# The residual added by TensorE as the first product of each stage's output, with the statistics read from PSUM, in an eight-stage transformer kernel

## The chip, the cores and the metric

The kernel runs on all 8 cores of one Trainium2 chip. Each core computes one of the eight sequences of the batch, with the same weights and without talking to the others. The metric is the device time of the slowest core in microseconds. An engine's busy time and its waits are read from one profiled execution.

## The reference, cut to what matters

x has 256 tokens of 256 features per core, all in fp32. Eight stages follow each other, and each adds its output to x:

```python
x = x + attention0(_layernorm(x))      # 16 heads, ALiBi mask
x = x + experts0(_layernorm(x))        # 16 experts of 176, 4 taken, and a shared one of 704
x = x + retention(_layernorm(x))       # 8 heads, short convolution, gated MLP
x = x + experts0(_layernorm(x))
x = x + slot_attention(_layernorm(x))  # 16 heads, 64 slots, gated
x = x + experts1(_layernorm(x))        # 8 experts of 176, 2 taken, and a shared one of 352
x = x + state_space(_layernorm(x))     # scan over 256 steps, 128 states
x = x + experts1(_layernorm(x))

def _layernorm(x, axis=-1, eps=1e-05):
    return (x - m) / jnp.sqrt(v + eps)   # m, v: mean and variance over the features
```

The retention stage returns h + y, where h is its own input plus its attention output, and y is the output of its MLP.

## The kernel before

Every stage is a block of its own (`l0_attention_block`, `ffn_block` four times, `retention_block`, `l1_attention_block`, `ssm_block`), in which the five engines each run a list written out by hand, with semaphores between them. The order of an engine's work is the order of the code. `program` runs the blocks one after the other; after each, `end_block` (L129 to L132) clears the block's semaphores and makes all engines meet at a barrier. No compute of a stage starts before all engines have finished the stage before; only the loads of the next stage's weights are issued ahead.

x lies in SBUF as `sh.x` (128 partitions, 2 token tiles of 256 features), its normalised form as `sh.xn`. A stage begins with TensorE transposing xn (`pe_features`, L177), then a filler product (`pe_stay_busy`, L185): a product of 128x512 through the identity whose result nobody reads, which keeps TensorE at work while other engines prepare. The trace shows a fp32 product as two records. The middle of a stage is its loop over heads, expert tiles or state pairs. Its output gathers in PSUM over all turns of that loop: `out` in the attention and expert blocks (`a_out`, `f_out` in the trace, named `a_out_bank` in the slot attention), `E` in the retention block (`rt_D`), `b_rows[0]` in the state-space block (`ss_b_rows`). The three products of `pe_three` (L163 to L165) make one product of higher precision out of split operands.

At a stage's end VectorE waits for the last output product and runs `dve_finish` (L150): it adds the PSUM output to x (L152), waits for that, takes the statistics of each tile (bn_stats, L138), aggregates them (L141), and adds eps (L143, `var_eps`). GpSimd raises that to -1/2 (`pool_rstd`, L158, `rstd`), and VectorE writes xn (L146). Meanwhile TensorE runs filler products (L185): four in the first attention, the retention and the state-space stage, three in the others and none in the last. ScalarE has no work at that time.

Before the loop that adds the down products, the retention block's VectorE adds hh, which is xn plus the attention output, to x (L1144). Its TensorE goes from the gate products (L987, banks A, B, C) straight to the three pairs of down products (L993), each of which waits for a factor that ScalarE (L1046) and VectorE (L1147) make. In the state-space block TensorE sums y through the identity (L1873), VectorE makes yT of it (L2120), and TensorE multiplies that by the output weights (L1893).

```python
chain.link(nc.vector.tensor_tensor(sh.x[:, :, :], sh.x[:, :, :], out, ALU.add))
dve_layer_norm(nc, sh, dve, chain, var_ready, rstd_ready)
```

## Time and profile before

| | us |
|---|---|
| median of 3 runs | 793.39 (793.11 to 797.45) |
| profiled execution, its own time | 795.48 |
| span of its slowest core (5) | 793.3 |
| spans of the eight cores | 775.7 to 793.3 |
| TensorE busy, of the span | 711.3 (90%) |
| VectorE | 617.2 (78%) |
| ScalarE | 449.9 (57%) |
| GpSimd | 388.5 (49%) |

The profile's shares are averages over eight stages of different kinds. What a change at a stage's end is worth has to be read there: which engine comes last to the barrier. The span runs from the first to the last instruction of a core; the execution's own time has the launch around it. TensorE's granted clock is given as a share of full speed (2.4 GHz).

### The profile page before, as it was taken

Reading aid. Unit: us, or ns where it says so; the run is one execution under the profiler, and the core shown is the slowest. Engines: PE = TensorE matmul, PEld = TensorE weight load, DVE = VectorE, ACT = ScalarE, POOL = GpSimd, SP = SyncE. Lnnn points to the kernel's source line nnn. Section 1 sums busy time; section 2 is a strip of 40 time slices with the busy share of each in tenths; the row PEclk is TensorE's granted clock in tenths of the full one; section 3 lists DMA queues with packets and bytes.
Section 4 is the critical chain, followed back from the end, with each engine's and each line's share of the span. In section 5 each row is a group of like instructions: output and inputs, shape, how many; then the busy total and the mean of one; then the engine's idle time right before and its main releaser. Section 6 shows DMA issues by size and latency. Waiting matters only on the chain. (4 is left out here: it accounts for less than half of the span.)

```text
span 793.3 us, 13467 instructions; the slowest of 8 cores (775.7 to 793.3 us)
## 1 busy us (share of the span) xinstructions
PE 711.3 (90%) x4466; PEld 608.4 (77%) x4466; DVE 617.2 (78%) x1201; ACT 449.9 (57%) x1124; POOL 388.5 (49%) x311
## 2 busy tenths in 40 slices
PE   5899979998998899988999998898489999999886
PEld 4788759995755899857989995784378778788685
DVE  3777669994422899858887885994799999999596
ACT  3655335552111555355656652546899999998342
POOL 2444134533111455264656642420289889898431
PEclk9999999998678788879999999999799999999999
DMA  6453015585000255801222320364423333331040
GB/s 194 159 155 107 2 40 162 163 261 184 0 1 0 81 178 150 266 3 34 68 78 90 111 100 1 101 187 144 111 81 105 97 105 101 102 103 54 20 141 14
DMA packets 30998, 80.45 MB, mean 101 GB/s; under 512 B 4449, under 2 KB 5857, under 8 KB 30578
## 3 DMA queue, kind: packets, MB, share of 16 engines
q1 hardware_dynamic: 30930, 79.60, 32.7%
q8 instruction: 36, 0.59, 0.3%
q14 instruction: 32, 0.26, 0.1%
HBM read 79.20 MB, written 0.39 MB: 100 GB/s over the span
## 5 line engine op out<-in xcount | busy, mean ns | idle before, releaser
L2002 POOL TENSOR_TENSOR ss_hc<-ss_state,ss_crow 128x1024 f32<-128x1024 f32 x64 | 149.0, 2354 | 46.7 <-DVE ss_state L2093 46.7
L170 POOL TENSOR_TENSOR f_gu_l<-ffn_inputs,f_gu_h 128x512 fp32r<-128x512 f32 x84 | 99.6, 1191 | 102.2 <-ACT f_gu_h L673 102.1
L2093 DVE TENSOR_TENSOR_SCAN ss_state<-ss_decay,ss_dbu 128x1024 f32<-128x1024 f32 x64 | 141.7, 2267 | 0.1
L1873 PE MATMUL ss_y<-ss_hc,ident 128*128 128x256 f32 x512 | 119.4, 384 | 7.0 <-DVE ss_rest L2032 6.0
L1873 PEld LDWEIGHTS ss_y<-ss_hc,ident 128*128 128x128 f32 x512 | 95.0, 192 | 19.2 <-issue 6.2
L1959 ACT ACTIVATE ss_decay<-ss_dt,ss_a_neg 128x256 f32<-128x256 f32 x256 | 106.1, 493 | 0.0
L163 PE MATMUL f_gu<-f_x_h,f_gu_h 128*128 128x256 f32 x280 | 82.0, 293 | 0.7 <-POOL f_gu_l L170 0.7
L164 PE MATMUL f_gu<-f_x_l,f_gu_h 128*128 128x256 f32 x280 | 81.3, 290 | 0.0
L165 PE MATMUL f_gu<-f_x_h,f_gu_l 128*128 128x256 f32 x280 | 81.1, 290 | 0.0
L170 POOL TENSOR_TENSOR a_w_l<-attn_inputs,a_w_h 128x512 fp32r<-128x512 f32 (+1 forms) x32 | 63.0, 1971 | 27.4 <-ACT a_w_h L1454 19.3
L673 ACT ACTIVATE f_gu_h<-ffn_inputs 128x512 fp32r<-128x512 f32 x84 | 51.3, 629 | 42.6 <-PEq L132 39.7
L1975 ACT ACTIVATE ss_scaled_u<-ss_uT,ss_bT 128x256 f32<-128x256 f32 x160 | 67.6, 492 | 0.0
L163 PE MATMUL f_out<-f_down_h,f_hidden_h 128*128 128x256 f32 x168 | 55.3, 329 | 5.2 <-DVE f_hidden_l L756 3.5
L679 ACT ACTIVATE f_act_g<-f_gu 128x256 f32<-128x256 f32 x70 | 26.8, 384 | 57.6 <-PE f_gu L165 57.4
L163 PEld LDWEIGHTS f_gu<-f_x_h,f_gu_h 128*128 128x128 f32 x280 | 56.4, 202 | 1.1 <-POOL f_gu_l L170 0.9
L756 DVE TENSOR_TENSOR f_hidden_l<-f_hidden,f_hidden_h 128x256 fp32r<-128x256 f32 x84 | 56.7, 675 | 0.6
L164 PEld LDWEIGHTS f_gu<-f_x_l,f_gu_h 128*128 128x128 f32 x280 | 56.5, 202 | 0.0
L165 PEld LDWEIGHTS f_gu<-f_x_h,f_gu_l 128*128 128x128 f32 x280 | 56.4, 201 | 0.0
L685 ACT ACTIVATE f_hidden_h<-f_hidden 128x256 fp32r<-128x256 f32 x84 | 35.0, 417 | 35.0 <-DVE f_hidden L742 34.2
L749 DVE CAST f_down_h<-ffn_inputs 128x256 fp32r<-128x256 f32 x84 | 51.9, 618 | 0.0
L1850 PE MATMUL ss_dbu<-ident,ss_scaled_u 128*128 128x128 f32 x320 | 42.5, 276 | 10.2 <-DVE ss_state L2093 9.8
L1850 PEld LDWEIGHTS ss_dbu<-ident,ss_scaled_u 128*128 128x128 f32 x320 | 35.9, 142 | 17.9 <-issue 11.1
(382 smaller groups left out, 1907.6 us busy)
## 6 DMA issues: line engine op xcount, KB each, us to landing
ffn_inputs<-in_f_w SPq DMA_DIRECT2D x84, 384.0 KB, 3.6
ss_crow<-ss_c_rows SPq DMA_DIRECT2D x64, 256.0 KB, 3.1
attn_inputs<-in_a_w SPq DMA_DIRECT2D x16, 640.0 KB, 4.3
attn_inputs<-in_a_w SPq DMA_DIRECT2D x16, 512.0 KB, 4.2
ffn_inputs<-in_f_hot SPq DMA_DIRECT2D x2, 896.0 KB, 11.0
attn_inputs<-in_rt_wqkvg SPq DMA_DIRECT2D x1, 1024.0 KB
attn_inputs<-in_rt_decay SPq DMA_DIRECT2D x1, 1024.0 KB, 11.7
ffn_inputs<-in_f_hot SPq DMA_DIRECT2D x2, 448.0 KB, 9.0
```

The lines of the kernel that those rows point to most:

```text
L163: nc.tensor.matmul(bank, highs[0], highs[1], start=start, stop=False, **kw)
L164: nc.tensor.matmul(bank, highs[0], lows[1], start=False, stop=False, **kw)
L165: return nc.tensor.matmul(bank, lows[0], highs[1], start=False, stop=stop, **kw)
L170: return nc.gpsimd.tensor_tensor(low, value, high.bitcast(F32), ALU.subtract)
L749: nc.vector.tensor_copy(down_h[:, t % DOWN, :], w[:, t % RING, GU:GU + D]).then_inc(down_high, 1)
L756: nc.vector.tensor_tensor(hidden_l[:, t % HIDDEN, :], hidden[:, t % HIDDEN, :], hidden_h[:, t % HIDDEN, :].bitcast(F32), ALU.subtract).the ...
L1850: last = nc.tensor.transpose(dbu[k % SLOTS][:, i, kc, half * P:(half + 1) * P], scaled_u[:, turns(k) % 2, i, half, kc * P:(kc + 1) * P], s ...
L1873: last = nc.tensor.matmul(y[:, m, :], sh.ident[:, :], hc[:, k % DEEP, i, m, :], start=k == 0 and i == 0 and m == 0, stop=k == PAIRS - 1 an ...
L1959: last = nc.scalar.activation(decay[:, k % DEEP, i, m, :], dt[:, m, :], ACT.Exp, scale=a_neg[:, m, 2 * k + i:2 * k + i + 1])
L1975: last = nc.scalar.activation(scaled_u[:, turns(k) % 2, i, half, :], uT[:, half, :], ACT.Copy, scale=bT[:, half, 2 * k + i:2 * k + i + 1])
L2002: nc.gpsimd.tensor_tensor(hc[:, i, 0:n, :, :], state[:, i, 0:n, :, :], crow[:, k % CROWS, 0:n, :].rearrange("p (i a) t -> p i a t", a=1).b ...
L2093: nc.vector.tensor_tensor_scan(state[:, i, :, :, :].rearrange("p i k t -> p (i k t)"), decay[:, i, :, :, :].rearrange("p i k t -> p (i k t)"),
```

## The change

The residual no longer goes over VectorE. TensorE adds x into the PSUM bank of the output, as a product of x with the identity that is the first of the bank's sum (`pe_residual`); the later output products only lose their start flag. In the attention and expert blocks this product stands in place of the filler product at the stage's start. In the state-space block it is new, between the last sums of y and the output products, and waits for the semaphore that says that the bank is free. In the retention block four products of half that width are new, two for x and two for hh, between the gate products and the down products; VectorE's add of hh to x is gone. TensorE waits for h_ready before it transposes.

At a stage's end VectorE takes the statistics straight from PSUM. ScalarE copies the bank to `sh.x` once VectorE has read it for the last time (`act_finish`; it waits for var_ready, as GpSimd does, and posts the new semaphore x_taken). VectorE waits for x_taken and then for rstd before it writes xn.

```diff
-def dve_layer_norm(nc, sh, dve, chain, var_ready, rstd_ready):
+def dve_layer_norm(nc, sh, dve, chain, x, var_ready, rstd_ready, x_taken=None):
 
     for j in range(CT):
-        chain.mark(nc.vector.bn_stats(sh.bn[:, j, :], sh.x[:, j, :]))
+        chain.mark(nc.vector.bn_stats(sh.bn[:, j, :], x[:, j, :]))
...
     nc.vector.tensor_scalar(sh.var_eps[:, :], sh.moments[:, :, 1], LN_EPS, None, ALU.add).then_inc(var_ready, 1)
+    if x_taken is not None:
+        dve.wait_ge(x_taken, 1)
     dve.wait_ge(rstd_ready, 1)
...
-def dve_finish(nc, sh, dve, chain, out, var_ready, rstd_ready):
-
-    chain.link(nc.vector.tensor_tensor(sh.x[:, :, :], sh.x[:, :, :], out, ALU.add))
-    dve_layer_norm(nc, sh, dve, chain, var_ready, rstd_ready)
+def pe_residual(nc, sh, out):
+
+    nc.tensor.matmul(out, sh.ident[:, :], sh.x[:, :, :], start=True, stop=False, skip_group_check=True)
+
+
+def act_finish(nc, sh, act, out, var_ready, x_taken):
+
+    act.wait_ge(var_ready, 1)
+    nc.scalar.activation(sh.x[:, :, :], out, ACT.Copy).then_inc(x_taken, 1)
```

In the attention and expert blocks (the three of them alike), with `act_finish` as ScalarE's last call and the new form of `dve_layer_norm` as VectorE's:

```diff
-                                    t == 0 and j == 0, t == T - 1, skip_group_check=True)
+                                    False, t == T - 1, skip_group_check=True)
...
-            pe_stay_busy(nc, sh, bcast[1][:, :], sh.xn, 1)
+            pe_residual(nc, sh, out[:, :, :])
...
+            act_finish(nc, sh, act, out[:, :, :], var_ready, x_taken)
...
             dve.wait_ge(down_done, T)
-            dve_finish(nc, sh, dve, chain, out[:, :, :], var_ready, rstd_ready)
+            dve_layer_norm(nc, sh, dve, chain, out[:, :, :], var_ready, rstd_ready, x_taken)
```

In the retention block:

```diff
             pe_stay_busy(nc, sh, E[:, 0, :], sh.xT, 3)
+            pe.wait_ge(h_ready, 1)
             pe.wait_ge(normed, 2)
...
+            for j in range(CT):
+                nc.tensor.matmul(E[:, j, 0:D], sh.ident[:, :], sh.x[:, j, :], start=True, stop=False, skip_group_check=True)
+                nc.tensor.matmul(E[:, j, 0:D], sh.ident[:, :], hh[:, j, :], start=False, stop=False, skip_group_check=True)
             for t in range(MT):
                 pe.wait_ge(hidden_ready, t + 1)
                 for j in range(CT):
                     last = nc.tensor.matmul(E[:, j, 0:D], act_g[:, t, j * P:(j + 1) * P], w_down[:, t, :],
-                                            start=t == 0, stop=t == MT - 1, skip_group_check=True)
+                                            start=False, stop=t == MT - 1, skip_group_check=True)
...
-            chain.link(nc.vector.tensor_tensor(sh.x[:, :, :], sh.x[:, :, :], hh[:, :, :], ALU.add))
```

In the state-space block:

```diff
+            pe.wait_ge(dbu_ready, len(direct))
+            pe_residual(nc, sh, b_rows[0][:, :, :])
             pe.wait_ge(y_ready, 1)
             pe.wait_ge(*loads.w_out_in)
             for j in range(CT):
                 for kc in range(KC):
                     last = nc.tensor.matmul(b_rows[0][:, j, :], yT[:, kc, j * P:(j + 1) * P], w_out[:, kc, :],
-                                            start=kc == 0, stop=kc == KC - 1, skip_group_check=True)
+                                            start=False, stop=kc == KC - 1, skip_group_check=True)
```

How the lists of the engines change at two places. TensorE in the retention stage before, from the gate products of the last two banks (rt_B, rt_C) over the down products (rt_D) to the filler:

```order
L987 MATMUL rt_B<-rt_featT,attn_inputs 128x256 x4
L987 MATMUL rt_C<-rt_featT,attn_inputs 128x256 x4
L993 MATMUL rt_D<-attn_inputs,rt_act_g 128x256 [waits rt_hidden_ready]
L993 MATMUL rt_D<-attn_inputs,rt_act_g 128x256
L993 MATMUL rt_D<-attn_inputs,rt_act_g 128x256 [waits rt_hidden_ready]
L185 MATMUL rt_A<-xT,ident 128x512 x4
```

And with the change:

```order
L998 MATMUL rt_B<-rt_featT,attn_inputs 128x256 x4
L998 MATMUL rt_C<-rt_featT,attn_inputs 128x256 x4
L1002 MATMUL rt_D<-x,ident 128x256
L1003 MATMUL rt_D<-rt_hh,ident 128x256
L1002 MATMUL rt_D<-x,ident 128x256
L1003 MATMUL rt_D<-rt_hh,ident 128x256
L1007 MATMUL rt_D<-attn_inputs,rt_act_g 128x256 [waits rt_hidden_ready]
L1007 MATMUL rt_D<-attn_inputs,rt_act_g 128x256
```

Four products stand in front of the down products, and nothing was taken from this place; the other down products and the filler follow as before.

VectorE at the end of the first expert stage before (f_out is the PSUM bank of the output):

```order
L152 TENSOR_TENSOR x<-x,f_out 128x512 [waits a0_z_high]
L138 BN_STATS bn<-x 128x6 [waits a0_z_ready]
L138 BN_STATS bn<-x 128x6
L46 MEMSET scratch 128x1 [waits a0_z_ready]
L141 BN_AGGR moments<-bn 128x2 x2
L143 TENSOR_SCALAR var_eps<-moments 128x2 [waits a0_z_ready]
L146 TENSOR_SCALAR xn<-x,moments,rstd 128x256 [waits a0_var]
```

And with the change:

```order
L138 BN_STATS bn<-f_out 128x6 [waits a0_z_high]
L138 BN_STATS bn<-f_out 128x6
L46 MEMSET scratch 128x1 [waits a0_z_ready]
L141 BN_AGGR moments<-bn 128x2 x2
L143 TENSOR_SCALAR var_eps<-moments 128x2 [waits a0_z_ready]
L148 TENSOR_SCALAR xn<-x,moments,rstd 128x256 [waits a0_var,a0_rstd]
```

The add of 128x512 has left VectorE, the statistics wait for the output product in its place, and the first write of xn has a second wait (semaphores carry the names of the first block that used their number: these are rstd_ready and x_taken).

## Rows read from the trace of the kernel before

**Rows 1.** the spans of the cores: the slowest and the next, with the granted TensorE clock

```profile
core 4: 789.6 us, clock 0.940
core 5: 793.3 us, clock 0.937
```

**Rows 2.** timeline, end of the first attention stage: start us, us, engine line op out<-in xcount [idle before <-releaser]

```profile
100.65 3.60 PE L185 MATMUL a_z_bank<-xT,ident 128*128 128x512 f32 x8
100.85 0.69 DVE L152 TENSOR_TENSOR x<-x,a_out 128x512 f32<-128x512 f32 x1 [1.08 <-PE a_out L165]
101.57 0.75 DVE L138 BATCH_NORM_STATS2 bn<-x 128x6 f32<-128x256 f32 x2
102.90 0.71 POOL L158 TENSOR_TENSOR rstd<-var_eps,minus_half 128x2 f32<-128x2 f32 x1 [6.28 <-DVE var_eps L143]
103.64 0.73 DVE L146 TENSOR_SCALAR xn<-x,moments,rstd 128x256 f32<-128x256 f32 x2 [0.83 <-POOL rstd L158]
105.24 0.31 POOL L709 MEMSET f_parts<- 128x256 bf16 x1 [1.64 <-POOLq L132]
```

**Rows 3.** timeline, end of the retention stage

```profile
245.40 2.27 PE L987 MATMUL rt_C<-rt_featT,attn_inputs 128*128 128x256 f32 x8
247.50 3.32 PE L993 MATMUL rt_D<-attn_inputs,rt_act_g 128*128 128x256 f32 x12
250.65 4.38 PE L185 MATMUL rt_A<-xT,ident 128*128 128x512 f32 x8
253.64 0.73 DVE L146 TENSOR_SCALAR xn<-x,moments,rstd 128x256 f32<-128x256 f32 x2 [0.81 <-POOL rstd L158]
255.92 0.31 POOL L709 MEMSET f_parts<- 128x256 bf16 x1 [2.32 <-POOLq L132]
```

**Rows 4.** timeline, end of the first expert stage

```profile
180.32 2.73 PE L185 MATMUL f_bcast<-xT,ident 128*128 128x512 f32 x6
183.29 0.74 DVE L146 TENSOR_SCALAR xn<-x,moments,rstd 128x256 f32<-128x256 f32 x2 [0.82 <-POOL rstd L158]
184.88 0.33 SPq L101 DMA_DIRECT2D ffn_inputs<-in_f_router  x1
```

**Rows 5.** timeline, end of the second expert stage

```profile
335.12 3.33 PE L185 MATMUL f_bcast<-xT,ident 128*128 128x512 f32 x6
338.10 0.74 DVE L146 TENSOR_SCALAR xn<-x,moments,rstd 128x256 f32<-128x256 f32 x2 [0.81 <-POOL rstd L158]
339.69 0.30 POOL L1525 MEMSET a_low<- 17x256 f32 x1 [1.63 <-POOLq L132]
```

**Rows 6.** timeline, end of the state-space stage

```profile
734.98 3.72 PE L1873 MATMUL ss_y<-ss_hc,ident 128*128 128x256 f32 x16 [1.07 <-POOL ss_hc L2002]
739.67 2.00 PE L1893 MATMUL ss_b_rows<-attn_inputs,ss_yT 128*128 128x256 f32 x8 [0.97 <-DVE ss_yT L2120]
741.50 3.60 PE L185 MATMUL ss_spare<-xT,ident 128*128 128x512 f32 x8
744.48 0.73 DVE L146 TENSOR_SCALAR xn<-x,moments,rstd 128x256 f32<-128x256 f32 x2 [0.81 <-POOL rstd L158]
746.27 0.31 POOL L709 MEMSET f_parts<- 128x256 bf16 x1 [1.83 <-POOLq L132]
```

**Rows 7.** one line's operations: duration ns min/median/max, first and last start us, forms

```profile
L1144 DVE TENSOR_TENSOR x<-x,rt_hh x1: 683/683/683, 239.3 to 239.3; 128x512 f32<-128x512 f32 x1
L400 ACT ACTIVATE a_v<-a_v_bank x8: 597/597/597, 20.6 to 90.6; 128x512 f32<-128x512 f32 x8
L506 DVE CAST a_z_h<-a_z_bank x16: 404/424/427, 27.2 to 98.9; 128x256 fp32r<-128x256 f32 x16
L749 DVE CAST f_down_h<-ffn_inputs x84: 278/285/1191, 108.7 to 782.0; 128x256 fp32r<-128x256 f32 x84
```

**Rows 8.** busy time and granted clock (PEclk) by stretch, in the retention stage

```profile
204.80:210.40 5.60, 4.86 (x31) 3.25 (x30) 2.44 (x9) 0.38 (x1) 0.00 (x0) 0.81 0.00 0
210.40:224.10 13.70, 13.70 (x38) 10.64 (x38) 2.85 (x9) 0.38 (x1) 0.00 (x0) 0.50 0.00 0
```

More of the change, by code:

```diff
@@ L255, in l0_attention_block @@
     z_done, z_high, z_ready, wo_done = s("z_done"), s("z_high"), s("z_ready"), s("wo_done")
-    own, var_ready, rstd_ready = s("own"), s("var"), s("rstd")
+    own, var_ready, rstd_ready, x_taken = s("own"), s("var"), s("rstd"), s("x_taken")
     with ExitStack() as ctx:
@@ L705, in _ @@
                     silu(t + AHEAD)
+            act_finish(nc, sh, act, out[:, :, :], var_ready, x_taken)
         @block.gpsimd
@@ L818, in _ @@
             dve.wait_ge(down_done, T)
-            dve_finish(nc, sh, dve, chain, out[:, :, :], var_ready, rstd_ready)
+            dve_layer_norm(nc, sh, dve, chain, out[:, :, :], var_ready, rstd_ready, x_taken)
 RT_HEADS, RT_TAPS, RT_MT = 8, 4, 3
@@ L860, in retention_block @@
     gate_done, act_ready, hidden_ready, down_done = s("gate_done"), s("act_ready"), s("hidden_ready"), s("down_done")
-    own, var_ready, rstd_ready = s("own"), s("var"), s("rstd")
+    own, var_ready, rstd_ready, x_taken = s("own"), s("var"), s("rstd"), s("x_taken")
     with ExitStack() as ctx:
@@ L1046, in _ @@
                 nc.scalar.activation(act_g[:, t, :], bank[:, 0, 0:S], ACT.Silu).then_inc(act_ready, 1)
+            act_finish(nc, sh, act, both(E), var_ready, x_taken)
         @block.gpsimd
@@ L1148, in _ @@
             dve.wait_ge(down_done, 1)
-            dve_finish(nc, sh, dve, chain, both(E), var_ready, rstd_ready)
+            dve_layer_norm(nc, sh, dve, chain, both(E), var_ready, rstd_ready, x_taken)
 A1_HEADS, A1_RING, A1_SLOTS, A1_LOW = 16, 6, 64, 16
@@ L1200, in l1_attention_block @@
     wo_high, wo_low = s("wo_high"), s("wo_low")
-    own, var_ready, rstd_ready = s("own"), s("var"), s("rstd")
+    own, var_ready, rstd_ready, x_taken = s("own"), s("var"), s("rstd"), s("x_taken")
     with ExitStack() as ctx:
@@ L1363, in output @@
                                     (oT_l[:, tokens], wo_l[:, h % SPLIT, :]),
-                                    h == 0 and j == 0, h == H - 1, skip_group_check=True)
+                                    False, h == H - 1, skip_group_check=True)
                 last.then_inc(wo_done, 1)
             pe_features(nc, sh.xn, sh.ident, (qk_bank, vg_bank), xT_banked)
-            pe_stay_busy(nc, sh, a_bank[:, :], sh.xn, 1)
+            pe_residual(nc, sh, out)
             pe.wait_ge(xT_ready, 2 * KC)
@@ L1521, in _ @@
                     take_esT(t + 1)
+            act_finish(nc, sh, act, out, var_ready, x_taken)
         @block.gpsimd
@@ L1675, in _ @@
             dve.wait_ge(wo_done, H)
-            dve_finish(nc, sh, dve, chain, out, var_ready, rstd_ready)
+            dve_layer_norm(nc, sh, dve, chain, out, var_ready, rstd_ready, x_taken)
 SS_STATES, SS_GROUPS, SS_ROWS = 128, 4, 32
@@ L1990, in _ @@
                     mid(1)
+            act_finish(nc, sh, act, b_rows[0][:, :, :], var_ready, x_taken)
         @block.gpsimd
```

10 lines of the change are left out of this document (6 added, 4 removed).

## The prediction

> **What bounds the kernel now.** I read the spans of the cores first [rows 1]: the slowest, core 5, takes 793.3 us, the next 789.6. All rows below are of core 5. Then the timeline around the end of each of the eight stages, because that is where the change works. The reader is to see a serial tail in them [rows 2]. VectorE adds the stage's output to x (0.69 us), takes statistics, GpSimd raises the variance to -1/2 (0.71), VectorE writes xn. Only then can the barrier between two stages open: xn ends at 104.37 and the next stage begins at 105.24, 0.87 later. TensorE meanwhile runs filler products (L185, pe_stay_busy), here until 104.25.
>
> The second thing to see is who holds the barrier. In the retention stage xn ends at 254.37 (253.64 + 0.73), yet the next stage begins at 255.92, 1.55 later; it is 0.89 after the filler's end, 255.03 (250.65 + 4.38) [rows 3]. So a stage ends at the later of two: xn's end + about 0.85, or the filler's end + 0.89. At the first expert stage the filler ends at 183.05, xn at 184.03, the next stage begins at 184.88 [rows 4]: VectorE sets it with 0.94 us to spare. Four of the eight ends are like that: this one, the slot attention's and those of both second-layer expert stages, of which the last has no filler. At the end of the second expert stage the filler runs slower and ends at 338.45, xn at 338.84, the next stage begins at 339.69 [rows 5]: 0.35 to spare. In the first attention stage it is 105.24 - 104.25 - 0.89 = 0.10. In the state-space stage filler and xn end at 745.10 and 745.21, the next stage begins at 746.27 [rows 6], a gap of 1.06 after xn rather than 0.85; if the extra 0.2 is after both, the slack is 0.07, if not 0.28. I take 0.10.
>
> **The change, part by part.** *The add at the stage end goes.* It frees 101.57 - 100.85 = 0.72 us at each of the eight ends, since the statistics can start where the add started [rows 2].
>
> *The statistics read PSUM, not SBUF.* No row has this operation on PSUM. Below: nothing, as nothing in the rows is quicker from PSUM. Above: a conversion of 128x256 takes 424 ns from PSUM and 285 from SBUF [rows 7], 139 ns more, times two. The nearest pair is an add that runs one element at a time in both: 689 ns with one operand in PSUM [rows 2] and 683 from SBUF [rows 7]. The statistics too take about what such an add of 256 elements takes, so I go by this pair: 0.01 each, 0.02 for two. That leaves 0.70 per stage end. The Trainium skill (VectorE: DVE Perf Modes, section "The TRN2 errata") speaks against the change here: it gives VectorE a fixed part of 120 cycles from PSUM and 58 from SBUF, an estimate by that page of 0.13 us less gain per stage end, or 0.5 us over the four; this trace's pair of adds, 6 ns apart, does not agree with it.
>
> *ScalarE copies x out.* It starts when var_eps is written, as GpSimd does. A copy of 128x512 from PSUM takes 597 ns on ScalarE [rows 7]; GpSimd's power takes 0.71, from 102.90, on the same signal [rows 2]. A copy that starts then ends at 103.50, rstd at 103.61, so the copy ends at least 0.1 us before rstd and costs nothing: the power covers it. Were it longer than 0.71 us, each further tenth would come off each end that VectorE sets. ScalarE has nothing queued behind the copy in a stage. VectorE's new wait for the copy stands before its wait for rstd, already met: 0 to 0.05 us.
>
> *TensorE adds x at the start of six stages.* The product stands where a filler of the same size stood (128x512 through the identity) and replaces it: nothing. Output products change only their start flag: nothing.
>
> *One new product in the state-space stage,* after the last sums and before the output products. TensorE idles there 0.97 us for VectorE's yT [rows 6]. The last sums end at 738.70 (734.98 + 3.72), the output products start at 739.67. Filler records of this size start 0.43 apart (3.60 for eight, overlapping a little at their ends); a product is two of them, 0.86. Even if it began only at 738.70, its slot would be free at 739.56: hidden, with 0.11 us to spare or more; it would cost up to 0.86 if yT no longer covered it. Its wait for dbu_ready is met long before, as is the retention stage's new wait for h_ready, so nothing queues behind them.
>
> *Four new products in the retention stage.* x and hh are added in ahead of the three pairs of down products. TensorE has no gap there: the last bank's gate products start at 245.40, the down products at 247.50, and these twelve records start 0.26 apart like the eight before them (3.32 us with the last one's length), so no factor is waited for [rows 3]. Four products of 128x256 take what the four gate products of one bank take, 247.50 - 245.40 = **2.10 us**, all of it on the path. The second add on VectorE that goes in return (L1144, 239.3 to 240.0, [rows 7]) is over before the gate products of the first bank start, two banks of 2.10 ahead of 245.40; the factors after it wait for those. It gives nothing.
>
> *Now the sum.* Where VectorE sets the end, 4 x 0.70 = 2.80. Second expert stage: only its slack, 0.35. First attention: 0.10. State-space: 0.10. Retention: TensorE's filler already sets the end, so 0. Together 3.35 gained, 2.10 lost: **-1.25 us**. The late one next is the filler: from there on a shorter VectorE tail gives nothing at four of eight ends. The profiled execution took 795.48 us; 795.48 - 1.25 = 794.2. It lies 2.1 above the median of the three runs (793.39; 793.11 to 797.45). For the median I forecast 793.39 - 1.25 = **792.1 us**. About 0.5% (4 us) is what a measurement of this kernel can tell from no change.
>
> **The rivals.**
> - *The filler does not hold the barrier.* Then each end gives 0.70, 5.60 in all, less 2.10: -3.5, 789.9 us. For it: ends are modelled. Against it: the retention stage's 1.55 [rows 3]. 8 in 100.
> - *The new reads are dearer:* 0.28 more per stage end by the conversion pair. Four ends then give 0.42, 1.68; with 0.35 + 0.20 and less 2.10 it comes to -0.1, 793.3 us. The page's rule, as a cost of its own, lies inside this case, at about 792.7. 15 in 100.
> - *Slower: the half-rate stretch.* From 210.4 to 224.1 TensorE was granted 0.50 of its clock (1.2 of 2.4 GHz) while busy all 13.70 us; it had been at 0.81 just before, busy 4.86 of 5.60 us [rows 8]. At 0.81 that work takes 13.7 x 0.50 / 0.81 = 8.5 us: the stretch costs 5.2. If the changed timing and the extra products put one more such stretch on the slowest core in the retention stage or the expert stage after it, where TensorE is packed, the result is -1.25 + 5.2 = +4.0, 797.3 us. It decides from a stretch of 3.3 us on: 3.3 x (1 - 0.50/0.81) = 1.25. Against it: nothing in the change leaves TensorE idle. 7 in 100.
> - *That stretch goes away,* by the same accident. The next core sets the time (789.6, [rows 1]): -3.7 - 1.25, 788.4 us. 8 in 100.
> - *The change does not do what it says for TensorE:* the four products find a gap I do not see, and cost nothing: -3.35, 790.0 us. 3 in 100.
>
> **How the numbers follow.** The forecast keeps 59 in 100; with its unknown terms alone it lies between 791.3 and 793.3, and with the scatter of medians of a few runs between 790.5 and 795. The range 788.8 to 796.4 takes in the first two rivals and the last, and the scatter upward that the three runs show; the two accidents of the clock are left out, with the far ends of the rest, together under 2 in 10. Faster by over 0.5% (under 789.4) needs the vanished stretch or the low side of the first rival: 0.11. Slower by over 0.5% (over 797.4) needs the new stretch: 0.06. Within 0.5%: 0.83.
>
> **What the changed profile would show.** At the first attention stage's end: statistics on PSUM starting 0.04 us after the last output product, about 0.42 us each; a ScalarE copy into x of 0.60 us that ends before rstd; xn ending 0.70 earlier relative to the last output product, but the next stage beginning 0.89 after the filler, not earlier. At the first expert stage's end the next stage 0.70 earlier. In the retention stage 2.1 us more between the last gate product and the first down product, and no wait of TensorE there. I am wrong if the next stages begin 0.70 earlier at the filler-bound ends, if xn waits for x_taken, if the retention products cost much less than 2 us, or if the state-space output products start later than 0.97 us after the last sum's end.

## The result and the profile after

The changed kernel's median is 791.18 us (22 executions, 788.5 to 843.47), that of the kernel before in the same session 797.15 us. The ratio is **0.9933, 95% interval 0.9907 to 0.9959**: 0.67% faster, 5.3 us of 797. I had forecast 0.16% (792.1 against 793.39) and "within 0.5%" with 0.83; "faster by over 0.5%" had 0.11. The interval begins at 0.41%, so it does not quite exclude my bin, but it does exclude 0.16%. In some executions the cores of one die have a mean granted clock under 0.925 and the time is some per cent longer (49 of 95 executions, whose cores are on record, of kernels without the change, 12 of 94 with it, cause open); the ratios leave out most of them, but not 8 of the 21 executions of the kernel before behind the last eight rows of the table further down, which flatters those ratios. The profiled execution took 791.29 us, 4.2 less than the one before (795.48). Core 5 is again the slowest:

```profile
core 5: 789.1 us, clock 0.938
```

The timeline of the first attention stage's end, core 5, answers to [rows 2]:

```profile
100.35 3.60 PE L192 MATMUL a_z_bank<-xT,ident 128*128 128x512 f32 x8
100.55 0.76 DVE L138 BATCH_NORM_STATS2 bn<-a_out 128x6 f32<-128x256 f32 x2 [1.07 <-PE a_out L172]
101.83 0.60 ACT L160 ACTIVATE x<-a_out 128x512 f32<-128x512 f32 x1 [6.70 <-DVE var_eps L143]
101.89 0.71 POOL L165 TENSOR_TENSOR rstd<-var_eps,minus_half 128x2 f32<-128x2 f32 x1 [5.56 <-DVE var_eps L143]
102.70 0.73 DVE L148 TENSOR_SCALAR xn<-x,moments,rstd 128x256 f32<-128x256 f32 x2 [0.90 <-POOL rstd L165]
104.80 0.31 POOL L719 MEMSET f_parts<- 128x256 bf16 x1 [2.20 <-POOLq L132]
```

The serial tail is as forecast. Statistics from PSUM take what they took from SBUF (0.76 for two, 0.75 before). The copy ends at 102.43, 0.17 before rstd (102.60). One thing is new: xn starts 0.10 after rstd's end, where it was 0.03 [rows 2]. The barrier is held by the filler: it ends at 103.95, the next stage begins 0.85 later, while xn had ended at 103.43. In the retention stage, from the last bank's gate products on, to be read beside [rows 3]:

```profile
244.66 2.27 PE L998 MATMUL rt_C<-rt_featT,attn_inputs 128*128 128x256 f32 x8
246.76 0.70 PE L1002 MATMUL rt_D<-x,ident 128*128 128x256 f32 x2
248.33 0.70 PE L1003 MATMUL rt_D<-rt_hh,ident 128*128 128x256 f32 x2
248.86 3.32 PE L1007 MATMUL rt_D<-attn_inputs,rt_act_g 128*128 128x256 f32 x12
...
252.01 4.37 PE L192 MATMUL rt_A<-xT,ident 128*128 128x512 f32 x8
254.35 0.74 DVE L148 TENSOR_SCALAR xn<-x,moments,rstd 128x256 f32<-128x256 f32 x2 [0.88 <-POOL rstd L165]
257.30 0.31 POOL L719 MEMSET f_parts<- 128x256 bf16 x1 [3.05 <-POOLq L132]
```

The four products take 248.86 - 246.76 = 2.10 us, all on the path. The filler ends at 256.38, the next stage begins 0.92 later. At the state-space stage's end, to be read beside [rows 6], the residual is hidden: its two records end at 736.38 (735.36 + 1.02), yT at 736.43 (735.56 + 0.87), and the output products start at 736.49.

```profile
735.36 1.02 PE L154 MATMUL ss_b_rows<-x,ident 128*128 128x512 f32 x2
735.56 0.87 DVE L2139 SCALAR_TENSOR_TENSOR ss_yT<-ss_hsT,attn_inputs,ss_y 128x256 f32<-128x256 f32 x2 [3.27 <-PE ss_y L1889]
...
736.49 2.00 PE L1911 MATMUL ss_b_rows<-attn_inputs,ss_yT 128*128 128x256 f32 x8
738.33 3.60 PE L192 MATMUL ss_spare<-xT,ident 128*128 128x512 f32 x8
740.66 0.73 DVE L148 TENSOR_SCALAR xn<-x,moments,rstd 128x256 f32<-128x256 f32 x2 [0.88 <-POOL rstd L165]
742.97 0.31 POOL L719 MEMSET f_parts<- 128x256 bf16 x1 [2.41 <-POOLq L132]
```

Where did the extra time come from? Stage lengths of core 5, from the start of a stage to that of the next:

| stage | before | after | difference | forecast |
|---|---|---|---|---|
| first attention | 105.24 | 104.80 | -0.44 | -0.10 |
| first expert | 79.64 | 79.17 | -0.47 | -0.70 |
| retention | 71.04 | 73.33 | +2.29 | +2.10 |
| second expert | 83.77 | 82.44 | -1.33 | -0.35 |
| **slot attention** | **155.02** | **151.78** | **-3.24** | **-0.70** |
| first expert, layer 2 | 44.34 | 43.79 | -0.55 | -0.70 |
| state-space | 207.22 | 207.66 | +0.44 | -0.10 |
| second expert, layer 2 | 44.48 | 43.54 | -0.94 | -0.70 |

One stage holds most of it. Laid side by side from the stage's start, VectorE, ScalarE and GpSimd stand within 0.02 us of each other between 58 and 62.5 us of the stage; then they part. The names in the rows: a_slot_w are a head's slot weights, a_og its gated output, a_qk the sum that makes queries and keys of a later head, all on VectorE; a_w_l is the low part of a later head's weights, on GpSimd. The timeline of VectorE and GpSimd there, kernel before:

```profile
402.18 0.29 DVE L1621 TENSOR_TENSOR a_slot_w<-a_exps,a_inv 128x128 f32<-128x128 f32 x1
402.61 0.61 DVE L1632 SCALAR_TENSOR_TENSOR a_og<-a_o_bank,a_rms,a_gate 128x128 f32<-128x128 f32 x2
...
405.34 2.36 POOL L170 TENSOR_TENSOR a_w_l<-attn_inputs,a_w_h 128x1024 fp32r<-128x1024 f32 x1 [1.24 <-ACT a_w_h L1454]
405.41 2.85 DVE L1583 TENSOR_TENSOR a_qk<-a_cosed,a_swapped 128x512 f32<-128x512 f32 x1
```

and the changed kernel:

```profile
402.24 0.29 DVE L1636 TENSOR_TENSOR a_slot_w<-a_exps,a_inv 128x128 f32<-128x128 f32 x1
...
402.45 0.60 DVE L1647 SCALAR_TENSOR_TENSOR a_og<-a_o_bank,a_rms,a_gate 128x128 f32<-128x128 f32 x2
...
405.24 0.68 DVE L1598 TENSOR_TENSOR a_qk<-a_cosed,a_swapped 128x512 f32<-128x512 f32 x1
405.41 2.74 POOL L177 TENSOR_TENSOR a_w_l<-attn_inputs,a_w_h 128x1024 fp32r<-128x1024 f32 x1 [1.25 <-ACT a_w_h L1468]
```

Two things are to be seen. First, VectorE's add a_qk takes 0.68 us when it starts before GpSimd's a_w_l and **2.85 when it starts 0.07 after it**. Both engines read SBUF. GpSimd's operation takes 2.36 us when it is first and 2.74 when it is second. Second, what decides is a pause of VectorE three microseconds earlier: a_og starts 0.43 after a_slot_w in the kernel before, 0.21 after it in the changed one and at nearly every other head. The row shows no idle time that another engine ended. TensorE then waits for a_qk, and its granted clock falls for a while (busy time and clock by stretch, before and after):

```profile
411.70:417.70 6.00, 6.00 (x34) 5.37 (x33) 4.27 (x11) 3.48 (x8) 2.85 (x4) 0.72 0.38 109
```

```profile
411.80:417.80 6.00, 6.00 (x47) 5.60 (x46) 4.76 (x10) 3.67 (x10) 3.71 (x3) 1.00 0.35 113
```

In the kernel before, each of the 8 cores has one late a_qk of 2.84 to 2.85 us; in the changed kernel none has. The Trainium skill (GPSIMD Engine Reference, section "Specifications") says that GpSimd shares its SBUF interfaces with VectorE, with contention when a VectorE instruction has two SBUF inputs; a_qk is such an instruction, and this trace agrees, at 2.85 against 0.68. (Both kernels have slow sums in the stage's first three heads, on core 5 2.66, 2.55 and 2.35 us before, 2.66, 2.19 and 2.37 after.)

What it costs can be read from one a_slot_w to the next. The head with the late sum takes 9.98 or 9.99 us on every core of the kernel before, 8.61 or 8.62 in the changed one: 1.37 us for the collision. The head behind it takes 9.5 to 9.6 us instead of 8.0 on four of the 8 cores, the ones where the clock falls, core 5 among them: 1.6 more there. With the 0.64 of the stage's end, less 0.36 that the changed kernel loses at the thirteenth head (further down), this is core 5's 3.24.

### The profile page after: what moved, and what is told of

Its sections match the earlier page's. It is cut to its first block and busy times, and to the rows that moved or that the text cites. A ratio compares the mean times of both kernels' runs of the same rounds, so it can differ in the third digit from the quotient of the medians.

```text
span 789.1 us, 13494 instructions; the slowest of 8 cores (771.8 to 789.1 us)
## 1 busy us (share of the span) xinstructions
PE 712.1 (90%) x4476; PEld 607.9 (77%) x4476; DVE 607.1 (77%) x1192; ACT 452.5 (57%) x1132; POOL 386.2 (49%) x311
## 5 line engine op out<-in xcount | busy, mean ns | idle before, releaser
L177 POOL TENSOR_TENSOR f_gu_l<-ffn_inputs,f_gu_h 128x512 fp32r<-128x512 f32 x84 | 96.9, 1159 | 104.8 <-ACT f_gu_h L682 104.7
L1889 PE MATMUL ss_y<-ss_hc,ident 128*128 128x256 f32 x512 | 121.0, 387 | 6.8 <-DVE ss_rest L2051 5.8
L761 DVE TENSOR_TENSOR f_down_l<-ffn_inputs,f_down_h 128x256 fp32r<-128x256 f32 x84 | 63.4, 755 | 2.9
L766 DVE TENSOR_TENSOR f_hidden_l<-f_hidden,f_hidden_h 128x256 fp32r<-128x256 f32 x84 | 48.9, 582 | 0.6 <-ACT f_hidden_h L694 0.5
L171 PE MATMUL f_out<-f_down_l,f_hidden_h 128*128 128x256 f32 x168 | 49.0, 292 | 0.0
```

Source lines behind the costliest of these rows:

```text
L171: nc.tensor.matmul(bank, highs[0], lows[1], start=False, stop=False, **kw)
L177: return nc.gpsimd.tensor_tensor(low, value, high.bitcast(F32), ALU.subtract)
L761: nc.vector.tensor_tensor(down_l[:, t % DOWN, :], w[:, t % RING, GU:GU + D], down_h[:, t % DOWN, :].bitcast(F32), ALU.subtract).then_inc(d ...
L766: nc.vector.tensor_tensor(hidden_l[:, t % HIDDEN, :], hidden[:, t % HIDDEN, :], hidden_h[:, t % HIDDEN, :].bitcast(F32), ALU.subtract).the ...
L1889: last = nc.tensor.matmul(y[:, m, :], sh.ident[:, :], hc[:, k % DEEP, i, m, :], start=k == 0 and i == 0 and m == 0, stop=k == PAIRS - 1 an ...
```

## The theory, and its rivals

**Theory.** The pause sits at a fixed place of VectorE's instruction stream, where the stream crosses from one fetched block into the next. The change takes one add out of VectorE's list at each stage end (two in the retention stage) and puts a wait of its own in: net of both, VectorE's list is two entries shorter by the slot attention, and the border no longer falls ahead of a_og. The time saved there is real, but has nothing to do with residuals. The DMA view shows transfers of instructions near the place: in the kernel before, a single one between 402.5 and 404 us, and none between 401 and 402.5:

```profile
q14 instruction: 1, 0.01, 1.9%
```

On core 5 the profile's page has 32 transfers of that queue with 0.26 MB in all, 8 KB each. This one begins 0.65 us after a_og has started (0.65 to 0.70 on the 8 cores), so a_og did not wait for it; in the changed kernel one begins 0.94 to 1.24 after a_og. It marks the place in the stream at most. **Rivals:** the stage gains by what the change does inside it, or by the clock; the edit itself is worth the whole 5 us.

Since TensorE's clock differs from core to core and from execution to execution, I compare besides the ratio the cores of the same clock: the median span over all cores with a mean granted clock of 0.930 to 0.948 ("low"), and of 0.97 or more ("full"), over the executions that the ratio counts.

| kernel | median us | ratio to before (95%) | low | full | late a_qk, longest |
|---|---|---|---|---|---|
| before (three sessions) | 800.41, 801.05, 805.16 | 1 | 791.0, 791.0, 791.2 | 778.7, 778.0, 779.2 | 2.85 |
| changed | 791.18 | 0.9933 (0.9907 to 0.9959) | 787.8 | 774.2 | 0.68 |
| after_plus2 | 793.24 | 0.9950 (0.9911 to 0.9989) | 789.1 | 775.4 | 2.85 |
| before_plus6 | 795.36 | 1.0013 (0.9975 to 1.0051) | 788.7 | - | 0.68 |
| ret_on_vector | 791.95 | 0.9927 (0.9882 to 0.9973) | 786.5 | 773.7 | 2.85 |
| short_fill | 786.95 | 0.9899 (0.9882 to 0.9916) | 783.8 | 772.1 | 0.68 |
| after_again | 791.25 | 0.9895 (0.9835 to 0.9955) | 787.5 | 772.9 | 0.68 |
| before_plus6_again | 796.19 | 0.9968 (0.9923 to 1.0012) | 788.8 | 776.2 | 0.68 |
| best | 792.92 | 0.9887 (0.9809 to 0.9965) | 783.5 | 769.0 | 0.68 |
| copy_late | 795.38 | 0.9970 (0.9922 to 1.0017) | 790.9 | 778.2 | 0.68 |
| before_order | 795.78 | 0.9890 (0.9791 to 0.9989) | 784.2 | 771.1 | 0.68 |
| after_order | 786.98 | 0.9838 (0.9736 to 0.9941) | 783.7 | 770.5 | 0.68 |
| best_order | 784.37 | 0.9834 (0.9747 to 0.9921) | 779.4 | 766.5 | 0.68 |
| short_fill_again | 788.55 | 0.9853 (0.9786 to 0.9919) | 784.4 | 772.8 | 0.68 |

"Late a_qk" is the longest from 50 us into the slot attention on; the value holds for every one of the 8 cores of each trace. Rows 3 to 6, 7 to 10 and 11 to 14 shared a session each; a dash stands for fewer than three such cores. The first session's changed kernel has no partner in this table whose cores are on record; after_again has: 3.5 us on the low cores and 5.1 on the full ones below the kernel before, against 3.2 and 4.5 for the first session's changed kernel beside the next session's kernel before. A kernel has 3 to 17 counted executions; when whole executions are drawn again at random, a difference of two low or two full medians moves by 1 to 2 us either way.

## The experiments

### Moving VectorE's instruction stream

after_plus2 is the changed kernel with

```diff
+            for i in range(2):
+                nc.vector.memset(sh.xT[:, 0, i:i + 1], 0.0)
             dve.wait_ge(x_in, 16)
             dve_layer_norm(nc, sh, dve, Chain(dve, own), sh.x, var_ready, rstd_ready)
```

> The changed kernel with two tiny memsets (128x1, of a tile nobody has written yet) ahead of VectorE's first statistics, where it waits for x. Nothing else differs. Theory of the shifted instruction stream: in the kernel before, VectorE starts the fifth a_og of the slot attention 0.43 us after the slot weights instead of 0.21, because its stream crosses the border of a block of instructions there; that makes the add a_qk at 65.72 us of the stage start 0.07 us after GpSimd's a_w_l and take 2.85 us instead of 0.68. The change moved VectorE's stream by two instructions, so two more put the pause back: the fifth a_og 0.43 after the slot weights, one late a_qk of 2.8 us on most cores, the slot attention 154 to 156 us instead of 151.6 to 153, and the time 2.3 to 3.2 us above the changed kernel, a ratio of 0.996 to 0.998 to the kernel before. Rival (the slot attention gains by what the change does inside it, or by the clock): it stays at 151.6 to 153 us, all late a_qk at 0.68, and the ratio stays at 0.991 to 0.995.

The timeline of core 5, VectorE and GpSimd:

```profile
403.65 0.29 DVE L1638 TENSOR_TENSOR a_slot_w<-a_exps,a_inv 128x128 f32<-128x128 f32 x1
404.08 0.61 DVE L1649 SCALAR_TENSOR_TENSOR a_og<-a_o_bank,a_rms,a_gate 128x128 f32<-128x128 f32 x2
...
406.88 2.85 DVE L1600 TENSOR_TENSOR a_qk<-a_cosed,a_swapped 128x512 f32<-128x512 f32 x1
...
406.82 2.36 POOL L177 TENSOR_TENSOR a_w_l<-attn_inputs,a_w_h 128x1024 fp32r<-128x1024 f32 x1 [1.25 <-ACT a_w_h L1470]
```

Two memsets 400 us earlier bring pause and collision back: a_og 0.43 after a_slot_w, the add at 2.84 to 2.85 on all 8 cores, that head at 9.98 us or more on all, the next one at 9.4 to 9.6 on six, the slot attention at 154.25 us (median of the cores; 152.33 in the changed kernel). The ratios' intervals overlap; the low cores stand 1.3 us, the full ones 1.2 above the changed kernel of another session, less than the 2.3 to 3.2 expected.

before_plus6 is the kernel before with six such memsets at the same place.

> The kernel before with six tiny memsets ahead of VectorE's first statistics. By the theory of the shifted instruction stream the border of the block now falls six instructions earlier, ahead of a_ms, which waits 0.6 us for ScalarE anyway, so the pause is hidden: no a_og at 0.43, no late a_qk of 2.8 us, the slot attention at 152.3 to 153.3 us instead of 154.4 to 156.3, and the time 1.9 to 3 us below the kernel before, a ratio of 0.996 to 0.998. Rival: the slot attention keeps its late a_qk of 2.8 us and the ratio is 1.000.

Core 3 (its slowest), where a_og now follows 0.21 after a_slot_w and a_qk is ahead of GpSimd:

```profile
403.73 0.29 DVE L1623 TENSOR_TENSOR a_slot_w<-a_exps,a_inv 128x128 f32<-128x128 f32 x1
403.94 0.60 DVE L1634 SCALAR_TENSOR_TENSOR a_og<-a_o_bank,a_rms,a_gate 128x128 f32<-128x128 f32 x2
406.73 0.68 DVE L1585 TENSOR_TENSOR a_qk<-a_cosed,a_swapped 128x512 f32<-128x512 f32 x1
```

The collision is gone on all cores, the slot attention is 153.40 instead of 154.96 (medians), and the low cores gain 2.3 us. The ratio, 1.0013 (0.9975 to 1.0051), does not show it: it goes by the slowest core of eight, whose clock differs from execution to execution, and its interval takes in a part of the 0.996 to 0.998 expected. Its repetition stood beside a second look at the changed kernel:

> The kernel before with six memsets ahead, once more: both this and the changed kernel are without the pause, so the difference between the two is what the edit itself is worth. My forecast's sum says 1.25 us (1.65 on cores at full clock, where the four retention products take 1.70 instead of 2.10). Rival (the edit itself is worth the whole 5 us): the cores of the same clock differ by 4 to 6 us between the two.

> The changed kernel once more, as the partner of the three below on the same chip. If the pause of VectorE is fixed by the place in the instruction stream, its trace shows again no a_og at 0.43 us and no late a_qk of 2.8 us on any core, the slot attention at 151.5 to 153.5 us. If that was luck of one execution, some cores show them. Ratio to before 0.991 to 0.996.

Again no late a_qk in either, on any core. The slot attention takes 152.65 and 152.08 us (medians). Between these two, both without the pause, the low cores differ by 788.8 - 787.5 = 1.3 us (forecast of the edit 1.25), the full ones by 776.2 - 772.9 = 3.3 (1.65 expected there). The ratios' intervals (0.9923 to 1.0012, and 0.9835 to 0.9955) overlap. The rival "the edit is worth the whole" asked for 4 to 6. It is out on the low cores (0.7 to 2.9 with executions drawn again); the full ones alone do not exclude it (1.5 to 5.3), but the slot attention does, where the two differ by 0.6 us.

### Taking the collision away, and leaving the pause

before_order and after_order let GpSimd wait for VectorE's sum in the slot attention; VectorE's list is untouched:

```diff
             rotate(0)
+            pool.wait_ge(qk_ready, 1)
             low_w(2)
             rotate(1)
             for t in range(H + 1):
                 if t + 3 < H:
+                    pool.wait_ge(qk_ready, t + 2)
                     low_w(t + 3)
```

> The kernel before; in the slot attention GpSimd waits for VectorE's sum a_qk of the head before it makes the low part of a later head's weights (a_w_l). VectorE's own stream is unchanged, so its pause ahead of the fifth a_og stays. If the loss comes from the overlap of the two engines and the pause only decides who is first, then the fifth a_og stays at 0.43 us, but no late a_qk takes 2.8 us, the slot attention takes 152 to 153.5 us instead of 154.4 to 156.3, and cores of the same clock are 1.5 to 3 us faster than in the kernel before. The first three sums (2.66, 2.55, 2.35 us now) should be 0.68 too, which gives up to 1 to 3 us more if the weights still come in time. Rival (the pause itself costs the time): a_qk falls to 0.68 but the stage stays at 154.5 or more.

Core 5 of before_order, VectorE, and the sum over all heads on core 1 (duration ns min/median/max):

```profile
380.09 0.29 DVE L1623 TENSOR_TENSOR a_slot_w<-a_exps,a_inv 128x128 f32<-128x128 f32 x1
...
380.52 0.61 DVE L1634 SCALAR_TENSOR_TENSOR a_og<-a_o_bank,a_rms,a_gate 128x128 f32<-128x128 f32 x2
...
383.32 0.68 DVE L1585 TENSOR_TENSOR a_qk<-a_cosed,a_swapped 128x512 f32<-128x512 f32 x1
```

```profile
L1585 DVE TENSOR_TENSOR a_qk<-a_cosed,a_swapped x16: 678/682/683, 344.4 to 461.1; 128x512 f32<-128x512 f32 x16
```

The pause is still there (0.43), and costs nothing: this head takes 8.61 or 8.62 us and the next 8.0 on all 8 cores, as without it. The three early collisions go as well, and the stage falls from 154.96 to **148.20 us** (medians), 4 us below what I expected. The low cores gain 7.0 us, the full ones 8.1, where I expected 1.5 to 3, or up to 3 more with the early sums. This settles the order of cause and effect: the overlap of the two engines costs the time, the pause only decides who is first.

> The changed kernel with the same wait of GpSimd in the slot attention. It had no late collision, so only the three early ones can go: between 0 and 3 us faster than the changed kernel on cores of the same clock. Against the kernel before with this wait it should be 1.25 us faster, as forecast for the edit itself; if the edit brings the slot attention more than its 0.64 at the end, this pair shows it.

The slot attention takes 148.12 us here: the 0.64 us that the edit saves at its end is not there. Side by side on core 5, the changed kernel falls 0.34 us behind at the first head and another 0.36 at the thirteenth, and is 0.66 late when the statistics begin. The first step is another pause. In the two kernels of the comparison it looks like this, VectorE, before and after:

```profile
354.31 0.96 DVE L1602 RECIPROCAL a_enz<-a_slot_bank 128x128 f32<-128x128 f32 x1 [1.40 <-ACT a_esT L1448]
```

```profile
354.71 0.96 DVE L1617 RECIPROCAL a_enz<-a_slot_bank 128x128 f32<-128x128 f32 x1 [1.76 <-ACT a_esT L1462]
```

An instruction transfer moves between 354.5 and 356 us in the changed kernel, between 351 and 352.5, ahead of the wait for a_esT, in the one before. Here a_enz starts 0.45 us after ScalarE's a_esT ends instead of 0.10, and at the thirteenth head 0.75 instead of 0.39. Both stand on all 8 cores of the six traces whose VectorE list is as in the changed kernel; in the other eight it is 0.10 on every core and 0.39 on all but two. So the moved border gives at one head and takes at two. The low cores of after_order stand 784.2 - 783.7 = 0.5 us below those of before_order, where 1.25 was forecast; with 4 and 3 counted executions this difference lies within the scatter. They stand 4.1 below the changed kernel's of the first session, where I expected 0 to 3.

### The four products and the filler

ret_on_vector puts the retention block back as it was (no products of x and hh, both adds on VectorE), in the changed kernel.

> The changed kernel with the retention block as it was before: no products of x and hh ahead of the down products, VectorE adds hh and the output. My forecast's term: the four products cost 2.10 us on the path and that stage's end is set by the filler in both, so this is 2.1 us faster than the changed kernel (ratio to before 0.990 to 0.992), the retention stage 58.9 to 59.1 us on cores at full clock. Rival (the products fill a gap): the same time as the changed kernel, 0.9933. The shift of VectorE's stream after this block is 1 instruction less than in the changed kernel, which could move the pause again; the slot attention is to be read for itself.

Cores at full clock throughout take 58.0 us for the retention stage (cores 3 and 5), against 59.7 at best in the changed kernel: 1.7, what 2.10 at a clock of 0.81 comes to at full clock. The late collision came back on all cores: VectorE's list moved again, to 955 recorded instructions ahead of that a_og, as many as in the kernel before. Even so the low cores stand 1.3 us below the changed kernel. The fair partner is after_plus2, of the same session and with the same late collision: 789.1 - 786.5 = 2.6 us on the low cores and 775.4 - 773.7 = 1.7 on the full ones, against 2.10 and 1.70. The ratio, 0.9927, is above the 0.990 to 0.992 expected, which did not count the collision. The products are no free ride, and the edit is better without them.

short_fill cuts filler in the changed kernel: 4 to 3 products at the end of the first attention and of the state-space stage, 4 to 2 at that of the retention stage.

> The changed kernel with fewer filler products at three stage ends: three instead of four in the first attention and the state-space stage, two instead of four in the retention stage. Theory (the later of filler + 0.9 and xn + 0.85 opens the barrier): in the slowest core's trace of the changed kernel xn ends 1.37, 2.21 and 1.58 us ahead of the next stage there, against 0.85 where xn sets it, so it gives 0.5 + 1.3 + 0.5 = 2.3 us, if the next stages keep their clock; ratio to before about 0.990. Rival (the barrier is not held by the filler): no change, 0.9933. Rival (the clock falls after the longer pause and the next stage pays): those three ends are shorter but the stages behind them longer by as much or more, 0.993 to 0.997.

The retention stage's end on core 3:

```profile
249.00 2.28 PE L192 MATMUL rt_A<-xT,ident 128*128 128x512 f32 x4
251.35 0.74 DVE L148 TENSOR_SCALAR xn<-x,moments,rstd 128x256 f32<-128x256 f32 x2 [0.88 <-POOL rstd L165]
253.02 0.31 POOL L719 MEMSET f_parts<- 128x256 bf16 x1 [1.78 <-POOLq L132]
```

The filler ends at 251.28, xn at 252.09, the next stage begins 0.93 after xn, instead of 2.21. At the other two ends it is 0.88 and 1.06 instead of 1.37 and 1.58. So the filler held the barrier, as forecast, and the first expert stage behind the first of them is no longer for it (79.1 us in both, medians).

> The changed kernel with fewer fillers, once more: the first look had four executions, whose slow-clock cores stood 4.2 us under those of the changed kernel where the trace explains 2.3. If the trace is right, the slow-clock cores come to 785 to 786.5 us here; if the fillers cost more than what they hold up at the barriers (by drawing the clock down), they stay at 783 to 784.5.

The low cores are at 784.4, close under the range of the first theory and inside that of the second: 3.1 to 4.0 us below the changed kernel's, where the barriers explain 2.3. The rest is open; the sessions differ by chip.

### The copy

copy_late starts ScalarE's copy by rstd:

```diff
-    act.wait_ge(var_ready, 1)
+    act.wait_ge(rstd_ready, 1)
     nc.scalar.activation(sh.x[:, :, :], out, ACT.Copy).then_inc(x_taken, 1)
```

> The changed kernel with ScalarE's copy of x started by rstd instead of var_eps, so that GpSimd's power no longer covers it. If the copy is really hidden now, xn starts 0.75 to 0.85 us later after rstd's end at each stage end (copy 0.05 + 0.60, then 0.2 to 0.27 for VectorE), the four or five ends that VectorE sets are longer by that, the others by what is left of their slack: 4 x 0.8 + 0.3 + 0.3 + 0.3 = 4 us more than the changed kernel. If x were taken by something else already late (the copy is not covered now), the increase is well under 0.6 us an end, 2.5 us in all.

The first expert stage's end, core 3:

```profile
182.80 0.70 POOL L165 TENSOR_TENSOR rstd<-var_eps,minus_half 128x2 f32<-128x2 f32 x1 [9.16 <-DVE var_eps L143]
183.53 0.60 ACT L160 ACTIVATE x<-f_out 128x512 f32<-128x512 f32 x1 [3.85 <-POOL rstd L165]
184.16 0.73 DVE L148 TENSOR_SCALAR xn<-x,moments,rstd 128x256 f32<-128x256 f32 x2 [1.45 <-ACT x L160]
```

xn starts 0.03 after the copy's end, 0.66 after rstd's, 0.56 later than with the copy under the power; I expected 0.75 to 0.85. The low cores lose 3.4 us against after_again, where I expected 4. Uncovered, the copy costs nearly all that the missing add gained.

Part of the 3.4 is another thing, which I had overlooked in the first pair too: the granted clock at the start of the second layer's first expert stage. TensorE stands still there between the last filler and the first transposes, as long as the tail lasts beyond the filler. The first product and the first 8 us, core 3, before and after:

```profile
479.13 0.63 PE L177 MATMUL f_gu<-ident,xn 128*128 128x128 f32 x4 [2.03 <-PEq L132]
479.10:487.10 8.00, 7.70 (x35) 6.91 (x36) 4.78 (x10) 5.68 (x12) 6.08 (x9) 0.59 0.12 32
```

```profile
476.02 0.63 PE L184 MATMUL f_gu<-ident,xn 128*128 128x128 f32 x4 [1.38 <-PEq L132]
475.98:483.98 8.00, 7.70 (x58) 6.90 (x59) 5.58 (x13) 6.34 (x14) 6.14 (x9) 1.00 0.16 52
```

After the 2.03 us the clock falls to 0.50 (the lower level, 1.2 GHz) for a while, and the stage takes 45.94 us instead of 43.78. The same stretch stands on 11 of the 32 cores traced with the old tail (before, both before_plus6, before_order), on none of the 72 with the new one, and on 6 of the 8 of copy_late, where the standstill is 1.93 us again. With the old tail the stage takes 45.6 to 46.1 us with the stretch and 44.0 to 44.3 without it, apart from two cores at a clock of 0.81. It went with the shorter tail and came back with the longer one, so the edit is worth some 0.5 us a core here beyond the length of its tail (an estimate: 1.6 us on 11 of 32). Why it falls on some of the cores only is open.

### Put together

> The changed kernel with the retention block as before (VectorE adds), three filler products instead of four at the end of the first attention and of the state-space stage and two at that of the retention stage, and seven memsets ahead of VectorE's first statistics, which move the border of the instruction block to where the six of the other kernel had it. Retention as before gives 2.1 us, or 1.4 of it with the add back on the path (filler no longer covers it); the fillers 2.3; no pause: together 3.5 to 4 us under the changed kernel, a ratio to before of 0.986 to 0.990. Rival (the pieces hide one another, or the clock falls behind the shorter fillers): 0.990 to 0.994.

best (ret_on_vector with the cut fillers and seven memsets ahead) came to 0.9887; its low cores are 4.0 us below after_again. In its profiled execution two cores took 160.3 us for the slot attention, at 0.81 of the clock until late.

> The changed kernel with the retention block as before, with three, two and three filler products at the ends of the first attention, the retention and the state-space stage, with GpSimd's wait in the slot attention and no memsets ahead; the two waits ahead of xn are written the other way round, so that the wait for rstd stands on the instruction itself and the one for x_taken in an instruction of its own ahead. Expected: xn starts 0.03 us after rstd instead of 0.10; ratio to before 0.986 to 0.990, 3 to 5 us under the changed kernel. If the clock or the early weights take it back: 0.990 to 0.994.

best_order has the retention block as before, the cut fillers, GpSimd's wait, and

```diff
-    if x_taken is not None:
-        dve.wait_ge(x_taken, 1)
     dve.wait_ge(rstd_ready, 1)
+    if x_taken is not None:
+        dve.wait_ge(x_taken, 1)
```

The first attention's end on core 3:

```profile
102.32 0.71 POOL L171 TENSOR_TENSOR rstd<-var_eps,minus_half 128x2 f32<-128x2 f32 x1 [5.55 <-DVE var_eps L143]
103.07 0.73 DVE L148 TENSOR_SCALAR xn<-x,moments,rstd 128x256 f32<-128x256 f32 x2 [0.83 <-POOL rstd L171]
104.68 0.31 POOL L725 MEMSET f_parts<- 128x256 bf16 x1 [1.65 <-POOLq L132]
```

xn starts 0.04 after rstd (103.03) instead of 0.10. **784.37 us, ratio 0.9834 (0.9747 to 0.9921)**, better than both kernels: its low cores are 11.8 us below those of the kernel before and 4.3 below after_order's. They are 8.4 below the changed kernel's of the first session, where I expected the time 3 to 5 lower. Most of it comes from the one wait of GpSimd (7.0 in before_order), which is no part of the change.

## Why the prediction was right or wrong, point by point

- **The number.** 791.18 us against 792.1 looks closer than it is, and that is luck: the median of the kernel before, 793.39 of three executions, became 797.15 of 22, and about half of what cores of equal clock gained (3.2 to 3.5 us on the low ones) is no term of the sum.
- **The rule of the barrier** (the later of filler and xn, then 0.82 to 1.06 us) held at every end I looked at, and short_fill showed that the filler was the holder, not a bystander. The rival "the filler does not hold the barrier" is out.
- **0.70 per stage end** was 0.64: from the last output product to xn's end 3.56 before, 2.92 after. The PSUM reads cost the 0.01 taken. What was mis-sized is the price of the second wait, 0.07 against 0 to 0.05; best_order gives it back by which wait stands on the instruction itself. The Trainium skill (VectorE: DVE Perf Modes, section "The TRN2 errata") asked for 0.13 more per end; the trace's statistics (0.76 for two against 0.75) disagree.
- **The copy hidden under the power:** right, and copy_late shows what hides it.
- **The four products, 2.10 on the path:** right (246.76 to 248.86). The residuals elsewhere: free, as forecast; the one of the state-space stage with 0.05 us to spare before yT, not 0.11.
- **The step that failed** is "Where VectorE sets the end, 4 x 0.70", for the slot attention. The sum took each stage as unchanged but for its end. That stage gave 3.24 us, not 0.70, since the shorter instruction list moved a pause of VectorE off the critical alignment with GpSimd, and with it went a collision (2.85 us for an add of 0.68, 1.37 of it on the path) and, on four of 8 cores, a fall of the clock worth 1.6. Against that stand two new pauses, of 0.35 and 0.36. I had no rival for it: all mine were about the edited places and the clock. The collision stood in the trace of before (a_qk 680 at least, 2848 at most), unread.
- **The sum of the edit itself,** 1.25 us, is near what the pairs with equal alignment show on low cores: 1.3 (both without the late collision), 791.0 - 789.1 = 1.9 (both with it), 0.5 (no collisions at all), each uncertain by 1 us or more. On full cores they are 3.3, 3.3 and 0.6, more than the 1.65 I worked out for them in two of three. The clock in the second layer's first expert stage is a term that the sum put at nothing, some 0.5 of this; the rest is open.
- **Not settled:** the second expert stage's -1.33 on core 5. At its end it gave what was forecast (the next stage 0.82 after the filler); the rest is lost in the loop, from a dip of TensorE's clock at 12 to 18 us of the stage that both kernels have, but not alike. The state-space stage's +0.44: in both kernels some cores stand about 0.55 us above the others there (207.1 and 207.7 after, 207.2 and 207.8 before), and core 5 changed sides.

## What to carry to other kernels

Before pricing an edit at its own place, look through the trace for operations of one form whose longest time is several times the shortest (here an add of 0.68 and 2.85 us), and see by how little the other engine was ahead: an edit that shifts instructions by one or two places, 400 us earlier, tipped it here. Order such a pair by a semaphore, and the time hangs on it no longer; here it was worth 7 us on the low cores, with the three early collisions that went along, over five times what the edit was forecast to give. And judge a small edit against a partner whose instruction list is padded to the same alignment, or an accident is taken for its effect.

## What the runs showed of the hardware

- VectorE pauses by 0.22 to 0.36 us at places that go by the count of instructions ahead. At this head all 8 cores had it in five of the 14 traces (before, after_plus2, ret_on_vector, before_order, best_order), in which 955 recorded VectorE instructions stand ahead of that a_og, and no core in the nine others, with 953, 961 or 962. In the six with 953 the stage's first a_enz pauses by 0.35 instead, on all 8 cores, and in none of the other eight. An 8 KB transfer of the instruction queue begins 0.6 to 1.2 us behind the start of the late a_og. That the fetch is the cause is inferred from these things; the fetch was not varied by itself, and no transfer was seen to end a pause. The Trainium skill (Runtime: NRT & Kernel Launch, section "Instruction fetch mechanics") gives blocks of 16 KiB and calls the crossing mostly hidden; this trace has 8 KB on that queue, and if the pause is such a crossing, it is hidden here only where VectorE waits for something else anyway.
- A VectorE add with two SBUF inputs of 128x512 takes 0.68 us alone or when ahead of GpSimd's 128x1024, and 2.85 when it starts 0.07 behind it. GpSimd's own operation takes 2.36 when ahead, 2.74 when behind, and mostly 2.37 or 2.38 in before_order, where the two no longer meet.
- Before the second layer's first expert stage, a standstill of TensorE of 2.03 or 1.93 us was followed by a stretch at a granted clock of 0.50 on 17 of 40 cores, one of 1.31 or 1.38 us on none of 72.
- Of two waits ahead of an instruction, the order in the code decides 0.06 us: 0.10 from rstd to xn with the late signal in a wait of its own, 0.04 with it on the instruction.
